# A recurrence of tanh stages on eight cores: each stage handled in one piece of 64 columns instead of two halves of 32

**Profile.** One profiled execution on the slowest core, in us unless ns is written; L12 is line 12 of the kernel. 1 busy time (PEld: TensorE's weight loads), 2 busy tenths in 40 slices (PEclk: granted clock), 3 DMA queues, 4 the chain that ended last, 5 costly groups with the idle time before them and its releaser, 6 DMA issues.

```text
span 536.5 us, 21742 instructions; the slowest of 8 cores (533.6 to 536.5 us)
## 1 busy us (share of the span) xinstructions
PE 462.1 (86%) x6604; PEld 348.0 (65%) x6604; DVE 471.9 (88%) x2664; ACT 270.6 (50%) x1337; POOL 306.3 (57%) x591
## 2 busy tenths in 40 slices
PE   0587899999898989888989899889988999689995
PEld 0587667766666666656666666667667668357774
DVE  2889998999999989998999999989998997599971
ACT  1345654446644644464445545644464544365651
POOL 2457754377547754775477757754775476414333
PEclk9999999999999999975555555555555557799999
DMA  7950000000100020001000100020002001422451
GB/s 167 339 206 2 2 4 2 23 3 4 56 9 1 4 59 6 2 4 57 7 3 3 56 9 4 2 61 4 3 3 60 4 3 42 138 97 81 138 177 60
DMA packets 10595, 25.54 MB, mean 48 GB/s; under 512 B 1904, under 2 KB 1904, under 8 KB 10096
## 3 DMA queue, kind: packets, MB, share of 16 engines
q1 hardware_dynamic: 9904, 23.60, 14.2%
q10 hardware_dynamic: 576, 0.56, 0.5%
HBM read 15.77 MB, written 8.39 MB: 45 GB/s over the span
## 4 chain that ended last, share of the span: by engine, by line
PE 43%; DVE 36%; issue 10%; DMA 5%; ACT 3%; POOL 1%; SPq 1%; POOLq 0%; DVEq 0%; ACTq 0%
PE psum L522 21%; DVE stage_out L984 9%; PE psum L510 8%; DVE psum L1004 7%; DVE tanh_delta L1025 7%; DMA wqkv_f<-w_qkv 5%; PE psum L624 4%; DVE psum L990 3%; DVE known L1036 3%; PE psum L581 3%; ACT tanh_f L767 2%; DVE head_sum L881 2%; PE psum L458 2%; PE psum L529 2%; DVE x_tile L1000 1%
## 5 line engine op out<-in xcount | busy, mean ns | idle before, releaser
L522 PEld LDWEIGHTS psum<-tanh_delta,coup_hi 128*128 128x128 f16 x4096 | 144.7, 107 | 122.0 <-DVE tanh_delta L1025 121.5
L522 PE MATMUL psum<-tanh_delta,coup_hi 128*128 128x16 f16 x4096 | 166.3, 177 | 40.0 <-DVE tanh_delta L1025 32.0
L767 ACT ACTIVATE tanh_f<-stage_out 128x32 f32<-128x32 f32 x384 | 68.0, 223 | 148.3 <-DVE stage_out L984 147.9
L984 DVE TENSOR_TENSOR stage_out<-psum,known 128x32 f32<-128x32 f32 x512 | 79.2, 189 | 8.9 <-PE psum L522 2.0
L1004 DVE SCALAR_TENSOR_TENSOR psum<-stage_out,psum 128x64 f32<-128x64 f32 x384 | 73.5, 222 | 1.5 <-issue 0.8
L1244 POOL TENSOR_TENSOR pd_part<-drive,p_state 128x64 f32<-128x64 f32 x64 | 21.0, 328 | 93.7 <-DVE p_state L1041 93.5
L510 PE MATMUL psum<-wqkv_hi,xg_hi 128*128 128x512 f32 (+1 forms) x129 | 71.3, 615 | 0.0
L510 PE MATMUL psum<-wqkv_lo,xg_hi 128*128 128x512 f32 (+1 forms) x143 | 71.0, 571 | 0.0
L510 PE MATMUL psum<-wqkv_hi,xg_lo 128*128 128x512 f32 (+1 forms) x143 | 70.1, 566 | 0.0
L1025 DVE TENSOR_TENSOR tanh_delta<-tanh_f,psum 128x32 f16<-128x32 f32 x384 | 58.6, 186 | 3.7 <-ACT tanh_f L767 2.5
L1257 POOL TENSOR_TENSOR pd_part<-p_part,drive 128x192 f32<-128x192 f32 x64 | 38.3, 598 | 31.6 <-ACT p_part L753 31.0
(11 more groups left out here) (145 smaller groups left out, 916.5 us busy)
## 6 DMA issues: line engine op xcount, KB each, us to landing
v_scratch<-v_row SPq DMA_DIRECT2D x16, 256.0 KB, 3.0
x_all<-v_scratch SPq DMA_DIRECT2D x8, 512.0 KB, 4.4
wqkv_f<-w_qkv SPq DMA_DIRECT2D x1, 3072.0 KB, 24.8
x_all<-x_T SPq DMA_DIRECT2D x4, 512.0 KB, 24.5
wemb_f<-w_emb SPq DMA_DIRECT2D x1, 2048.0 KB, 16.0
x_scratch<-x_row SPq DMA_DIRECT2D x8, 256.0 KB, 2.8
x_in<-x_scratch SPq DMA_DIRECT2D x8, 256.0 KB, 4.6
out<-wemb_f SPq DMA_DIRECT2D x8, 256.0 KB, 4.5
```

Of the source, the lines that this page charges most:

```text
L522: mm = pe.matmul(ps_chunk(chunk), w[:, k, chunk * P:(chunk + 1) * P], x[:, k, :], start=(anew and k == 0 and chunk % 2 == 0), stop=(k == C ...
L767: act.activation(tanh_of(n)[:, half], stage_in(n)[:, half], ACT.Tanh, scale=to_q[s]).then_inc(tanh_f32_ready, 1)
L984: dve.tensor_tensor(stage_out[n % STAGES][:, half], ps_couple[h], known[n % 2][:, half], ALU.add)._wait_ge(coupled, 2 * n + h + 1).then_in ...
```

**Old kernel.**

- time, median of 3 (lowest to highest): 538.86 us (538.82 to 539.25)
- the profiled execution's own time: 538.09 us
- its span, slowest core (all cores): 536.5 us (533.6 to 536.5)
- granted TensorE clock of the cores, mean: 0.636 to 0.992
- PE busy: 462.1 us, 86%
- weight loads busy: 348.0 us, 65%
- DVE busy: 471.9 us, 88%
- ACT busy: 270.6 us, 50%
- POOL busy: 306.3 us, 57%
- additions that make a stage's input (L984): 512, first at 20.0 us, last at 446.8 us

**Task.**

```python
def _derivative(q, p, drive, coupling, bias):
    i_couple = jnp.tanh(q) @ coupling.T
    dq = q - q ** 3 / 3.0 - p + drive + i_couple + bias
    dp = EPSILON * (q + ALPHA - BETA * p)
    return (dq, dp)
...
x = x + _L0_cond_ref(cond_2048, cond_2048, x, L0_cond_coupling, L0_cond_bias)      # 64 steps x 4 derivatives
x = x + _L1_cond_ref(x, cond_2048[:, None, :], ...)                               # norm, qkv, 16 heads, output product
```

**Modification.** The two halves become one piece. The addition, the tanh and the subtraction are one instruction over 64 columns each, the counts that hand the pieces on go up by one a stage instead of two, and TensorE issues the products for the first two chunks, the product with the identity, and the products for the last two chunks, and signals once, after all 17. The sums stay in the same two PSUM banks; one access pattern now covers both. The other waits are renumbered to match.

```diff
-        ps_couple = [psum[:, 2 * h, 0:HALF] for h in range(2)]
+        ps_couple = psum[:, 0:4, 0:HALF].rearrange("p (h two) x -> p h two x", two=2)[:, :, 0, :]
...
-                pe.wait_ge(input_ready, 2 * n + 2)
+                pe.wait_ge(input_ready, n + 1)
                 if n % STAGES == MOVED_STAGE and n > STAGES:
                     products(coup_lo, tanh_moved, range(C), range(C), after=(moved_ready, n // STAGES)).then_inc(moved_used, 1)
-                products(coup_hi, tanh_delta, first, first, after=(delta_ready, 2 * n + 1))
-                products(coup_hi, tanh_delta, first, second, after=(delta_ready, 2 * n + 2))
-                products(coup_hi, tanh_delta, second, first).then_inc(coupled, 1)
+                products(coup_hi, tanh_delta, range(C), first, after=(delta_ready, n + 1))
                 sum_issued(tanh_delta)
-                products(coup_hi, tanh_delta, second, second).then_inc(coupled, 1)
+                products(coup_hi, tanh_delta, range(C), second).then_inc(coupled, 1)
...
-                for h in range(2):
-                    half = slice(h * HALF, (h + 1) * HALF)
-                    act.wait_ge(input_ready, 2 * n + h + 1)
-                    act.activation(tanh_of(n)[:, half], stage_in(n)[:, half], ACT.Tanh, scale=to_q[s]).then_inc(tanh_f32_ready, 1)
+                act.wait_ge(input_ready, n + 1)
+                act.activation(tanh_of(n)[:, :], stage_in(n)[:, :], ACT.Tanh, scale=to_q[s]).then_inc(tanh_f32_ready, 1)
...
-            def gather(n, h):
-
-                half = slice(h * HALF, (h + 1) * HALF)
-                if h == 0:
-                    dve.wait_ge(known_ready, n + 1)
-                dve.tensor_tensor(stage_out[n % STAGES][:, half], ps_couple[h], known[n % 2][:, half],
-                                  ALU.add)._wait_ge(coupled, 2 * n + h + 1).then_inc(input_ready, 1)
+            def gather(n):
+
+                dve.wait_ge(known_ready, n + 1)
+                by_half = lambda a: a.rearrange("p (h x) -> p h x", h=2)
+                dve.tensor_tensor(by_half(stage_out[n % STAGES][:, :]), ps_couple, by_half(known[n % 2][:, :]),
+                                  ALU.add)._wait_ge(coupled, n + 1).then_inc(input_ready, 1)
...
-            def tanh_change(n, h):
-
-                chunks, half = slice(2 * h, 2 * h + 2), slice(h * HALF, (h + 1) * HALF)
-                by_chunk = lambda a: a.rearrange("p (c b) -> p c b", b=B)
+            def tanh_change(n):
+
                 if n == 0:
                     dve.wait_ge(tanh_first_ready, 1)
-                    issued = tanh_first[:, chunks, :]
+                    issued = tanh_first[:, :, :].rearrange("p c b -> p (c b)")
                 else:
-                    issued = by_chunk(ps_issued[:, half])
-                dve.tensor_tensor(tanh_delta[:, chunks, :], by_chunk(tanh_of(n)[:, half]), issued,
-                                  ALU.subtract)._wait_ge(tanh_f32_ready, 2 * n + h + 1).then_inc(delta_ready, 1)
+                    issued = ps_issued
+                dve.tensor_tensor(tanh_delta[:, :, :].rearrange("p c b -> p (c b)"), tanh_of(n)[:, :], issued,
+                                  ALU.subtract)._wait_ge(tanh_f32_ready, n + 1).then_inc(delta_ready, 1)
...
-                tanh_change(n, 0)
-                tanh_change(n, 1)
+                tanh_change(n)
...
-                gather(n, 0)
-                gather(n, 1)
+                gather(n)
```

More of the change, by code:

```diff
@@ L626, in project_out @@
                         mm.then_inc(Y_ready, 1)
-            pe.wait_ge(input_ready, 2 * INST + 2)
+            pe.wait_ge(input_ready, INST + 1)
             scores(0)
@@ L990, in clip_q @@
                 dve.tensor_scalar(dst[:, :], stage_out[STAGES - 1][:, :], q_limit[:, 0:1], q_limit[:, 1:2], ALU.min,
-                                  ALU.max)._wait_ge(input_ready, 2 * STAGES * t + 2).then_inc(done, 1)
+                                  ALU.max)._wait_ge(input_ready, STAGES * t + 1).then_inc(done, 1)
             def add_x1(t):
@@ L1011, in add_to_p @@
                 else:
-                    dve.wait_ge(input_ready, 2 * (STAGES * t + s) + 2)
+                    dve.wait_ge(input_ready, STAGES * t + s + 1)
                     add_to(p_sum[:, :], stage_out[s - 1][:, :], QTOP[s],
                            p_sum[:, :])._wait_ge(p_sum_step, STAGES * t + s).then_inc(p_sum_step, 1)
-            def tanh_change(n, h):
-                chunks, half = slice(2 * h, 2 * h + 2), slice(h * HALF, (h + 1) * HALF)
-                by_chunk = lambda a: a.rearrange("p (c b) -> p c b", b=B)
+            def tanh_change(n):
                 if n == 0:
                     dve.wait_ge(tanh_first_ready, 1)
-                    issued = tanh_first[:, chunks, :]
+                    issued = tanh_first[:, :, :].rearrange("p c b -> p (c b)")
                 else:
-                    issued = by_chunk(ps_issued[:, half])
-                dve.tensor_tensor(tanh_delta[:, chunks, :], by_chunk(tanh_of(n)[:, half]), issued,
-                                  ALU.subtract)._wait_ge(tanh_f32_ready, 2 * n + h + 1).then_inc(delta_ready, 1)
+                    issued = ps_issued
+                dve.tensor_tensor(tanh_delta[:, :, :].rearrange("p c b -> p (c b)"), tanh_of(n)[:, :], issued,
+                                  ALU.subtract)._wait_ge(tanh_f32_ready, n + 1).then_inc(delta_ready, 1)
             def find_own(n):
@@ L1050, in stage0 @@
                 else:
-                    dve.wait_ge(tanh_f32_ready, 2)
+                    dve.wait_ge(tanh_f32_ready, 1)
                     dve.tensor_copy(tanh_first[:, :, :].rearrange("p c b -> p (c b)"), tanh_of(0)[:, :]).then_inc(tanh_first_ready, 1)
                 background(n)
-                tanh_change(n, 0)
-                tanh_change(n, 1)
+                tanh_change(n)
                 if t == 0:
@@ L1081, in stage2 @@
                 n = STAGES * t + 2
-                dve.wait_ge(input_ready, 2 * n)
+                dve.wait_ge(input_ready, n)
                 add_to(base[:, 2, :], stage_out[0][:, :], GAIN[2][1], base[:, 2, :])._wait_ge(base2_step, t + 1).then_inc(base_ready, 1)
@@ L1132, in find_scale @@
                 dve.wait_ge(scale_ready, 2)
-                dve.tensor_scalar(q_first[:, :], flat, scale[:, 0:1], 1.0 / STEP_IN[0], ALU.mult, ALU.mult).then_inc(input_ready, 2)
+                dve.tensor_scalar(q_first[:, :], flat, scale[:, 0:1], 1.0 / STEP_IN[0], ALU.mult, ALU.mult).then_inc(input_ready, 1)
                 dve.wait_ge(cols_in, 16)
@@ L1246, in find_moved @@
             def find_moved(t):
-                pool.wait_ge(tanh_f32_ready, 2 * STAGES * t + 2)
+                pool.wait_ge(tanh_f32_ready, STAGES * t + 1)
                 if t >= 2:
```

**Estimate beforehand.** The prediction took the recurrence's ring of latencies as the bound. Two of four stages paying 0.25 us, less 0.1 us per step, gave 64 x (2 x 0.25 - 0.1) = 26 us, so 564 us, range 550 to 582.

**Effect.** The edit cost 1.4% of the run time.

The changed kernel takes 546.41 us (median of 4, 545.49 to 546.50), against 538.84 us (537.07 to 539.25) for the kernel before in the same comparison. The ratio is 1.0143, with a 95% interval of 1.0118 to 1.0168. One piece is 7.6 us slower than two halves.

The account below looks back on a forecast made before the run.

Parts of the forecast that it names:

- A ring of latencies, not of throughput: Recurrence of 256 stages, 20 to about 447 us: latencies bound it, and whole pieces make every link wait for the one before.
- The rival, that VectorE's issue is the limit: VectorE, 88% busy: two instructions fewer in 256 stages free 61 us, a quarter reaching the end, about 524 us; faster: 0.05.
- Each link gets longer by about 31 ns, 0.09 us for three: Addition at 64 columns takes 220 ns against 189 at 32; the same assumed for tanh and subtraction, 0.09 us together.
- 0.16 us is added: Start of the addition: waiting for all 17 products instead of the first 12 adds 0.16 us in a stage products limit.
- I charge two of four stages in full: Of each step's four stages, two pay the full 0.25 us, over 64 steps.
- One in four waits for VectorE's own side work: One stage in four has its addition held by VectorE's side work, so waiting for the whole costs little there.
- Two fewer VectorE instructions give back something like 0.1 us per step: In the side-work stage and the stage beginning a step, two fewer VectorE instructions return about 0.1 us per step.

**Why the prediction was wrong.**

The direction was right and the size was not: 564 us forecast (550 to 582), 546.4 measured, +7.6 us instead of +25.

Each stage of the recurrence is a ring: products, an addition, a tanh, a subtraction, products again. The addition needs the products and `known`, the rest of the derivative, which VectorE works out beside the ring.

The main cause of the measured outcome: in two halves, an addition could start after 12 of the 17 products and each link carried 32 columns. In one piece it starts only when the last product is done, 0.037 us after its end in every kind of stage, and each link carries 64 columns. In the third stage of a step this makes the ring 0.20 us longer by the median (1.38 to 1.58 us; 0.11 for the products, 0.09 for the links), 0.174 by the mean, and 64 of those are 11.1 us, more than the whole loss. With the addition alone made whole the kernel lost 7.0 us, with tanh and subtraction alone made whole 4.1 us.

Point by point:

- "A ring of latencies, not of throughput" held for the changed kernel: VectorE lost 512 instructions and 35 us of busy time, and the time grew. In the kernel before, VectorE's side work came last in most stages, but by its order and not by its amount: one instruction of it moved ahead, and none left out, gave 6.7 us. The rival, that VectorE's issue is the limit and the change brings 524 us, was refuted by the measured time itself.
- "Each link gets longer by about 31 ns, 0.09 us for three" held. Addition to tanh went from 0.292 to 0.325 us, tanh to subtraction from 0.262 to 0.288, subtraction to products from 0.244 to 0.278: 0.093 us in all.
- "0.16 us is added" by the wait for all 17 products was too large: from the first product to the addition it went from 0.578 to 0.687 us, 0.11 us. I took the first half's addition to be released by the 12th product, since it started 0.08 us after that one's end. It was not. In the stage I read, "known" had ended at 152.06, and the addition at 152.17 came 0.11 us behind it, the same gap as in the stage that I did call held by side work:

```profile
151.85 0.21 DVE L1036 TENSOR_TENSOR known<-psum,own 128x64 f32<-128x64 f32 x1
```

  Where the 12th product does hold the addition, the addition starts 0.038 us after its end; in this kind of stage it was 0.075. And the new order of the products, which the forecast left out, made the 17 of them 0.01 us shorter, from 0.660 to 0.650 us. So a stage that pays pays 0.20 and not 0.25 us.
- "I charge two of four stages in full" is the step that failed. One pays in full. The other one that I charged, with the correction products, pays 0.056 us: in the kernel before, these 16 products already held the stage's own back by about 0.2 us, and with one piece that wait is gone, so most of the new wait replaces an old one. Even without them that stage would not have paid in full, for VectorE's clip of p came next: the stage took 1.47 us then, and 1.58 with one piece. With 15 of the 16 left out, the kernel before got 5.1 us faster, the changed one kept its time, and the gap between the two grew to 12.5 us.
- "One in four waits for VectorE's own side work" was an undercount: three in four did. Where side work already held the addition about as long as the last product does now, waiting for all the products costs nothing. In the second stage of a step the addition started 0.122 us after the last product's end even before the change. That this is why that stage pays nothing was shown by moving one instruction of its side work ahead: the kernel before got 6.7 us faster, the changed one stayed at 546.0 us, and the gap between the two grew to 14.8 us.
- "Two fewer VectorE instructions give back something like 0.1 us per step" held in size: the first stage of a step became 0.084 us shorter and the second 0.031, 0.115 us per step. In the first stage two clips stand between the addition and the subtraction. From the first addition to the subtraction it took 0.865 us before and 0.739 after; with the addition alone made whole it was 0.739 too, with tanh and subtraction alone made whole 0.865. So there it is the single addition that lets the clips begin sooner. The second stage gave nothing back with either part alone, and why it does with both was not shown.

Put into the forecast's own sum, the measured changes of the stages give 64 x (0.174 + 0.056 - 0.115) = 7.4 us, as they must, against the forecast 64 x (0.25 + 0.25 - 0.1) = 26 us. The links and the give-back were right; the stages that pay, and with them the products' term, were not.

How the 7.0 us of the whole addition divide between the wait for five more products and its 64 columns was read from its trace alone: 0.119 and 0.033 us in the third stage of a step. No run waited for 17 products with two halves.

**What to carry to other kernels.**

In this ring of several engines, splitting each link in two paid only in those stages that the ring itself holds; before pricing a change of the ring, find for each kind of stage which input of the joining instruction came last, by the gap that repeats exactly. A wait that the change adds is not added to a wait that it makes needless: price the new chain from end to end, side work and all, and take the difference. And once side work has been moved out of the way, the same choice of pieces can be worth twice as much (7.6 us here, 14.8 after one instruction was moved), so it is judged again after each such move.

**What the runs showed of the hardware.**

- What a wait costs depended on where it stands. The wait for `known` is an instruction of its own ahead of the addition (L983 of the kernel before), and the addition started 0.104 us after `known` ended, in three kinds of stage and by the median of all eight cores: 0.038 us to the wait instruction, 0.066 from there. Where the waiting instruction carries the wait itself, it started sooner, across engines or on one: the addition 0.037 us after the (modelled) end of the last product, the subtraction 0.033 us after the tanh, and `known` in a step's first stage 0.034 us after the VectorE instruction that it needs. The tanh, whose wait stands ahead of it as well, started 0.100 us after the addition. Both kinds in a row, in the kernel before (148.84 to 148.88, then 149.10 to 149.20), and the wait instruction from the view of its line:

```profile
148.62 0.22 DVE L1061 SCALAR_TENSOR_TENSOR psum<-psum,q_copy 128x64 f32<-128x64 f32 x1
148.88 0.22 DVE L1063 TENSOR_TENSOR known<-base,psum 128x64 f32<-128x64 f32 x1
149.20 0.29 DVE L984 TENSOR_TENSOR stage_out<-psum,known 128x32 f32<-128x32 f32 x2
```

```profile
L983 DVEq EVENT_SEMAPHORE  x256: 21/21/21, 19.8 to 446.4; - x128
```

  No run moved such a wait into the instruction behind it, so what that would save is not shown.
- VectorE instructions that don't wait for each other start 0.13 to 0.14 us apart while each lasts 0.22 us. So a chain of dependent small VectorE instructions is dearer than its count suggests.
- Doubling the columns cost little: the addition 189 to 225 ns, the tanh 223 to 258 ns, the subtraction 186 to 219 ns. The Trainium skill, page "VectorE: DVE Perf Modes", section "The TRN2 errata", states a fixed cost per instruction and (N + 151) / 0.96 ns for an fp32 addition of two tensors. An estimate by that formula is 191 ns at 32 columns and 224 at 64; the traces agree, with 189 and 225 ns, though one operand here lies in PSUM.
- TensorE's granted clock did not show in the time. In the profiled execution before, core 2 had 0.992 of full speed on average and its recurrence took 426.5 us; core 6 had 0.636 and its recurrence took 426.6 us. Two timeline rows of core 5 stand for it, the same 12 products in two of the stages that have correction products: 0.47 us at 153.17, where the granted clock was 1.00 (2.4 GHz), and 0.47 us at 301.45, where it was 0.50 (1.2 GHz).

```profile
153.17 0.47 PE L522 MATMUL psum<-tanh_delta,coup_hi 128*128 128x16 f16 x12
...
301.45 0.47 PE L522 MATMUL psum<-tanh_delta,coup_hi 128*128 128x16 f16 x12
```
